# V of the next batch computed in the second half-step into a buffer of its own, with the norm and projection work of a fused attention and expert kernel re-placed around it

**Trace summary.** How to read it: one execution, slowest core, us unless ns; L and a number is a source line. 1 busy time by engine, 2 the same in 40 slices (tenths; PEclk the granted TensorE clock), 3 DMA queues, 4 the chain that set the end, 5 groups by cost and what they waited for, 6 DMA issues and landing times. The chain is left out here.

```text
span 1157.0 us, 23579 instructions
## 1 busy us (share of the span) xinstructions
PE 966.6 (84%) x7465; PEld 801.6 (69%) x7465; DVE 598.3 (52%) x1500; ACT 570.6 (49%) x1127; POOL 480.6 (42%) x688
## 2 busy tenths in 40 slices
PE   6857899998999998989840799999989999999930
PEld 1435676666666676667520699999989999999930
DVE  5545566657666776656432344444544354544324
ACT  2303556455555555464610555565655565655515
POOL 5141415343425253422133645445445544544523
PEclk9988999999999999999975799999999999999975
DMA  6082536374553536254511622433424242232246
GB/s 145 18 173 88 129 74 166 74 164 92 121 134 91 144 77 153 61 142 81 180 42 47 164 37 49 115 73 82 112 46 109 46 81 37 47 46 38 50 89 224
DMA packets 73205, 111.01 MB, mean 96 GB/s; under 512 B 10688, under 2 KB 56128, under 8 KB 69952
## 3 DMA queue, kind: packets, MB, share of 16 engines
q1 hardware_dynamic: 51696, 85.39, 29.3%
q0 software_dynamic: 17296, 20.79, 11.1%
q10 hardware_dynamic: 4160, 4.19, 1.1%
HBM read 67.29 MB, written 40.70 MB: 93 GB/s over the span
## 5 line engine op out<-in xcount | busy, mean ns | idle before, releaser
L842 DVE TENSOR_REDUCE mx<-sm 128x1 f32<-128x512 f32 (+2 forms) x384 | 180.2, 505 | 122.6 <-PE sm L1205 121.8
L689 ACT ACTIVATE probs<-st 128x512 f32<-128x512 f32 x320 | 187.4, 598 | 104.1 <-PE st L1218 92.1
L1659 ACT ACTIVATE hT<-ph,b_s 128x256 f32<-128x256 f32 x296 | 124.7, 475 | 132.3 <-PE ph L1594 130.7
L1608 PE MATMUL py<-w_hi,hT_hi 128*128 128x256 f32 x592 | 171.4, 289 | 14.9 <-issue 11.8
L1727 DVE TENSOR_TENSOR hT_lo<-hT,hT_hi 128x512 fp32r<-128x512 f32 x148 | 102.1, 690 | 149.3 <-ACT hT_hi L1662 149.2
L1594 PE MATMUL ph<-xT_hi,w_hi 128*128 128x256 f32 x592 | 169.5, 286 | 2.6 <-DVE xT_lo L1706 2.6
L1594 PE MATMUL ph<-xT_lo,w_hi 128*128 128x256 f32 x592 | 169.1, 286 | 0.0
L1594 PE MATMUL ph<-xT_hi,w_lo 128*128 128x256 f32 x592 | 168.9, 285 | 0.0
L1608 PE MATMUL py<-w_hi,hT_lo 128*128 128x256 f32 x592 | 168.4, 285 | 0.0
L1608 PE MATMUL py<-w_lo,hT_hi 128*128 128x256 f32 x592 | 168.3, 284 | 0.0
L1205 PE MATMUL sm<-ks,qs 112*128 112x512 f32 (+3 forms) x512 | 155.1, 370 | 0.0
(11 more groups left out here) (203 smaller groups left out, 1804.2 us busy)
## 6 DMA issues: line engine op xcount, KB each, us to landing
scratch_qk<-early SPq DMA_DIRECT2D x32, 512.0 KB, 2.8
early<-in_w SPq DMA_DIRECT2D x16, 1024.0 KB, 5.2
qs<-scratch_qk SPq DMA_DIRECT2D x32, 256.0 KB, 3.9
ks<-scratch_qk SPq DMA_DIRECT2D x32, 256.0 KB, 5.8
early<-in_x SPq DMA_DIRECT2D x8, 512.0 KB, 5.9
qs<-scratch_qk SPq DMA_DIRECT2D x32, 128.0 KB, 4.6
ks<-scratch_qk SPq DMA_DIRECT2D x32, 128.0 KB, 5.2
xb<-in_x SPq DMA_DIRECT2D x8, 512.0 KB, 7.0
```

The lines of the kernel that those rows point to most:

```text
L689: nc.scalar.activation(probs[:, q, JOBS * (pair % 2) + j, :], st[n % ST_BANKS][:, :], ACT.Exp).then_inc(st_free, 1)
L842: ins = nc.vector.tensor_reduce(mx[:, 2 * pair + a, t:t + 1], bank[:, at:at + cols], AX.X, ALU.max)
L1608: ins = nc.tensor.matmul(py[h][:, 0:D], lhs[:, f, cols], rhs[e % 2][:, f, :], start=(f == 0 and n == 0), stop=(f == FC - 1 and n == 2))
L1659: nc.scalar.activation(hT[:, f, :], ph[i][:, f % 2, :], ACT.Relu, bias=b1_s[:, e, f:f + 1], scale=1.0).then_inc(h_ready, 1)
```

**Timings so far.**

- median of 3 runs: 1156.45 us (1152.86 to 1161.38)
- profiled execution, its own time: 1158.89 us
- span of its profile: 1157.0 us
- TensorE matmul busy: 966.6 us (84%)
- VectorE busy: 598.3 us (52%)
- ScalarE busy: 570.6 us (49%)
- GpSimd busy: 480.6 us (42%)
- granted TensorE clock, mean: 0.94

**Reference program.**

```python
# x: (8, 512, 256), 16 heads of 16, 8 experts, top 2
mu, var = mean(x), mean((x - mu)**2)
xn = (x - mu) * rsqrt(var + 1e-5) * gamma + beta
q, k, v = xn @ Wq.T + bq, xn @ Wk.T + bk, xn @ Wv.T + bv      # split into heads
attn = einsum('bhnd,bhmd->bhnm', q, k) / 4 + rel              # rel: interpolated 32x32 bias
attn = softmax(where(mask, -inf, attn))                       # causal
out = einsum('bhnm,bhmd->bhnd', attn, v) @ Wo.T + bo
x1 = layernorm(x + out)
gate = x1 @ W_gate                                            # top 2 of 8 experts
x2 = layernorm(x1 + mean over experts of mask * (relu(x1 @ W1 + b1) @ W2 + b2))
```

**Patch.**

- V of the next batch is projected in jobs 9 and 11 of the second half-step and copied by ScalarE into `v_next`, a buffer of its own over the region of `wv_s`. At the start of the next batch one ScalarE copy (`v_moved`) brings it into `vaug`; the first `values` wait for it (`v_ready`). The two `project_v` at the batch boundary are gone.
- The rows of batch b + 2 are transposed in jobs 14 and 16 of the second half-step instead of those of b + 1 in jobs 2 and 3 of the first.
- Q and K projections stand in jobs 5, 7 and 4, 7 instead of 7, 9 and 5, 8; the row statistics, means and first guess of the norms one or two jobs earlier; positions and slots one job earlier; three rank operations of VectorE behind the negation of the maxima.
- The two leading `query_scores` of a half-step are issued behind `transpose_max` and ahead of the last `values` of the half-step before, instead of behind these.
- Stores and row loads of Q and of K are waited for apart (a semaphore each).
- At the start, `wo`, `bo` and `wg` are loaded early, and the bias product with `wo` is made ahead of the first scores; TensorE no longer waits for the list constants ahead of the first half-step, but behind it.

```diff
-STEP_GEN = (6, 4)
+STEP_GEN = (3, 7)
-QK_AT = ((7, 9), (5, 8))
+QK_AT = ((5, 7), (4, 7))
-VALUES_LEFT_AT = 0
+V_AT = (9, 11)
-X_AT = (2, 3)
-LAST_COLUMNS_AT = 4
-ROWS_AT = (6, 8)
+FIRST_X_AT = (1, 2)
+X_AT = (14, 16)
+LAST_COLUMNS_AT = 3
+ROWS_AT = (4, 6)
-MORE_X1_COLUMNS_AT = 2
-COLUMNS_AT = 5
+MORE_X1_COLUMNS_AT = 3
+COLUMNS_AT = 7
-POSITIONS_AT = 11
-X1_AT = (17, 18, 19)
-X1_MORE_AT = 0
+POSITIONS_AT = 10
+X1_AT = (17, 18)
+X1_MORE_AT = (0, 1)
-STATS_AT = (0, 1, 2, 6)
+STATS_AT = (0, 1, 2, 3)
-PARTS_AT = (4, 5)
-MEANS_AT = 7
-ROWS_OUT_AT = (8, 10)
-ROW_STATS_AT = (9, 11)
-ROW_MEANS_AT = 12
-GUESS_AT = 13
+FIRST_PARTS_AT = (3, 4)
+PARTS_AT = (16, 18)
+MEANS_AT = 5
+ROWS_OUT_AT = (6, 8)
+ROW_STATS_AT = (7, 9)
+ROW_MEANS_AT = 10
+GUESS_AT = 11
-RANKS_AT = 11
-TOTALS_AT = 12
-SLOTS_AT = 13
-SHARES_AT = 14
-MASKS_AT = 15
-RANK_SHARES_AT = 16
-WEIGHTS_AT = 18
-RANK_SLOTS_AT = 19
+SLOTS_AT = 12
+RANKS_AT = 13
+TOTALS_AT = 14
+SHARES_AT = 15
+MASKS_AT = 16
...
+        v_next = part(2048, 1024, "p (a t h d) -> p a t h d", a=2, t=NT, h=HH)
...
+            def v_moved(b):
+
+                act.wait_ge(gen_free, v_gen(b - 1) + 2).then_inc(act_wait_apart, 1)
+                nc.scalar.copy(vaug[:, :, :, :, 0:DH].rearrange("p a t h d -> p (a t h) d"),
+                               v_next[:, :, :, :, :].rearrange("p a t h d -> p (a t h) d")).then_inc(v_ready, 1)
...
-            def step(b, half, post, more):
+            def step(b, half, post, more, more_x):
                 un = 2 * b + half
-                g = FIRST_GEN + GEN * b + half * STEP_GEN[0]
+                if half == 0 and post:
+                    v_moved(b)
                 for n in range(UJOBS):
...
+                    if more and half and n in V_AT:
+                        j = V_AT.index(n)
+                        v_out(j, v_gen(b) + j, v_next)
+                    if more_x and half and n in X_AT:
+                        high_part(x_gen(b), X_AT.index(n))
...
                 if ahead:
-                    neg_out(un + 1, max_gen(g, half, more))
+                    neg_out(un + 1, max_gen(b, half, more, more_x))
                 if half and post:
+                    rank_shares()
+                    rank_weights(b - 1)
+                    rank_slots()
                     indices()
...
+            pe.wait_ge(lists_w_in, 48)
+            pe.wait_ge(bias_ready, 4)
+            for c in range(DC):
+                ins = nc.tensor.matmul(po[:, 0:D], bvb[:, c, :], wo_s[:, c, :], start=(c == 0), stop=(c == DC - 1))
+            ins.then_inc(bo_in, 1)
...
             transpose_max(0, PROLOGUE_GEN - 1)
-            pe.wait_ge(lists_consts, LISTS_CONSTS)
-            pe.wait_ge(lists_w_in, 48)
-            pe.wait_ge(bias_ready, 4)
-            for c in range(DC):
-                ins = nc.tensor.matmul(po[:, 0:D], bvb[:, c, :], wo_s[:, c, :], start=(c == 0), stop=(c == DC - 1))
-            ins.then_inc(bo_in, 1)
...
-                for n in range(LEAD):
-                    query(n)
                 pe.wait_ge(max_in, 16 * (un + 1))
...
                 if ahead:
-                    transpose_max(un + 1, max_gen(g, half, more))
+                    transpose_max(un + 1, max_gen(b, half, more, more_x))
+                if more:
+                    leading(b, half)
                 values(un, half, 1, po_at(b, post, f"v{half}1"))
-                if half and more:
-                    project_v(0, g + 3)
```

More of the change, by code:

```diff
@@ L311, in attention @@
         split_step, split_ready = sem("split_step"), sem("split_ready")
-        scr_out = [sem(f"scr_out{i}") for i in range(2)]
+        scr_out = [[sem(f"scr_out{i}{j}") for j in range(2)] for i in range(2)]
         rows_in = [[sem(f"rows_in{i}{j}") for j in range(2)] for i in range(2)]
+        v_ready = sem("v_ready")
         st_ready, st_free = sem("st_ready"), sem("st_free")
@@ L327, in attention @@
         block = ctx.enter_context(nc.Block())
-        CONSTS = 11
-        LISTS_CONSTS = 20
+        CONSTS = 12
+        LISTS_CONSTS = 19
         WEIGHTS = 9
@@ L343, in guessed_at, with step_gen, qk_gen, v_gen @@
             return 2 * LN_STEPS + LN_MORE * (b + 1)
[L345 to L349, removed]
+        def step_gen(b, half):
+            first = isinstance(b, int) and b == 0 and half == 0
+            last = isinstance(b, int) and b == B - 1
+            return FIRST_GEN + GEN * b + half * STEP_GEN[0] + (0 if first or last else DC)
+        def qk_gen(b, half):
+            first = isinstance(b, int) and b == 0 and half == 0
+            return step_gen(b, half) + (DC if first else 0)
+        def v_gen(b):
+            return step_gen(b, 1) + 2
+        def x_gen(b):
+            return step_gen(b, 1) + 4 if not isinstance(b, int) or b >= 0 else FIRST_GEN
+        def max_gen(b, half, more, more_x):
+            if not more:
+                return step_gen(b, half)
+            if half and more_x:
+                return x_gen(b) + 2
+            return v_gen(b) + 2 if half else qk_gen(b, 0) + 2
         @block.sync
         def _(sp):
-            sp.sem_inc(scr_out[1], 32)
+            for a in range(2):
+                sp.sem_inc(scr_out[1][a], 16)
             sp.sem_inc(x1_out, 32)
@@ L372, in _ @@
                          mt_r[:, :, :].bitcast(F32).to_broadcast([2 * S, H, N])).then_inc(ks_rel, 16)
+            sp.wait_ge(consts, 1)
+            for dst, src in ((wo_s[:, :, :], w["wo"].rearrange("(k p) o -> p k o", p=P)),
+                             (bo_s[:, 0, :], w["bo"].partition_broadcast(P)),
+                             (wg_s[:, :, 0:E], w["wg"].rearrange("(k p) e -> p k e", p=P))):
+                sp.dma_start(dst, src).then_inc(lists_w_in, 16)
             def load_x(b):
@@ L377, in load_x, with store_split, stored, load_rows @@
                              ).then_inc(x_in, 16)
[L379 to L387, removed]
+            def store_split(b, half, a):
+                sp.wait_ge(split_ready, 2 * (2 * b + half) + a + 1)
+                sp.dma_start(scratch_qk[half, a].rearrange("t p n -> p t n"), qsp[:, a, :, :].bitcast(F32)
+                             ).then_inc(scr_out[half][a], 16)
+            def stored(b, half, a):
+                sp.wait_ge(scr_out[half][a], 16 * (b + 1 + half)).then_inc(sp_wait_apart, 1)
+            def load_rows(b, half, part, sides):
                 heads = slice(HH // 2 * part, HH // 2 * (part + 1))
@@ L392, in load_rows @@
                 at = QK_AT_ROW
-                for dst, src in ((qs[at:at + 2 * DH], q_parts), (qs[at + 2 * DH:at + 3 * DH], q_parts[0:DH]),
-                                 (ks[at:at + DH], k_parts[0:DH]), (ks[at + DH:at + 3 * DH], k_parts)):
-                    sp.dma_start(dst[:, half, heads, :].bitcast(F32), src[:, heads, :]).then_inc(rows_in[half][part], 16)
+                of = (((qs[at:at + 2 * DH], q_parts), (qs[at + 2 * DH:at + 3 * DH], q_parts[0:DH])),
+                      ((ks[at:at + DH], k_parts[0:DH]), (ks[at + DH:at + 3 * DH], k_parts)))
+                for side in sides:
+                    for dst, src in of[side]:
+                        sp.dma_start(dst[:, half, heads, :].bitcast(F32), src[:, heads, :]
+                                     ).then_inc(rows_in[half][part], 16)
             def load_max(g, half):
@@ L422, in step @@
                 if more:
[L423 to L427, removed]
+                    store_split(b + 1, half, 0)
+                    sp.wait_ge(st_ready, UJOBS * un + UJOBS // 2).then_inc(sp_wait_apart, 1)
+                    stored(b + 1, half, 0)
+                    load_rows(b + 1, half, 0, (0,))
+                    store_split(b + 1, half, 1)
+                    stored(b + 1, half, 1)
+                    load_rows(b + 1, half, 0, (1,))
                 if half == 0:
@@ L430, in step @@
                 if more or half == 0:
-                    load_max(max_gen(g, half, more), 1 - half)
+                    load_max(max_gen(b, half, more, more_x), 1 - half)
                 if more:
                     sp.wait_ge(st_ready, UJOBS * (un + 1))
-                    load_rows(b + 1, half, 1)
+                    load_rows(b + 1, half, 1, (0, 1))
             for half in range(2):
-                store_split(0, half)
-                sp.wait_ge(scr_out[half], 32 * (1 + half))
+                for a in range(2):
+                    store_split(0, half, a)
                 for h in range(2):
-                    load_rows(0, half, h)
+                    for a in range(2):
+                        if h == 0:
+                            stored(0, half, a)
+                        load_rows(0, half, h, (a,))
             load_max(PROLOGUE_GEN - 1, 0)
@@ L443, in _ @@
             sp.wait_ge(lists_consts, LISTS_CONSTS)
[L444 to L447, removed]
             for dst in (rows, acc):
@@ L455, in _ @@
                     step(b, half, True, True, True)
-            for b in (B - 3, B - 2):
-                for half in range(2):
```

(121 more changed lines are left out.)

38 lines of the change are left out of this document (14 added, 24 removed).

**After the run.** The edit saved 1.2% of the run time.

| | before | after |
|---|---|---|
| median | 1154.65 us (1152.61 to 1161.38) | 1141.59 us (1139.49 to 1143.47) |
| ratio, 95% interval | | 0.9876 (0.983 to 0.9923) |
| profiled execution, its own time | 1158.89 us | 1140.85 us |
| span | 1157.0 us | 1139.0 us |
| TensorE, VectorE, ScalarE busy | 966.6, 598.3, 570.6 us | 968.9, 595.9, 571.6 us |

The changed kernel is 1.24% faster by the ratio, about 14 us; the two medians lie 13 us apart. The work of the engines is the same within 3 us; idle time of TensorE went. The two traces lie 18 us apart, more than the medians, as the traced execution of the kernel before took 1158.89 us, 4 us above its median. All of the 18 us is there at the last maxima of attention: VectorE negates them at 558.54 us before and at 540.53 us after.

A forecast was written before the change was run, and what follows sets the result against it. The prediction took TensorE as the bound in attention, busy 59.1 of 65 us. From 1156.45 us it subtracted 6 for the start and 8.4 for 7 batches at net 1.2, giving 1142 us, between 1130 and 1154.

The forecast's parts named there:

- 1.2 us from each of seven batches: Attention loop: net gain per further batch, 2.6 us of waits gone less 1.4 us of new ones; 8.4 us in all.
- TensorE is the bound, and only its idle time can be won: Attention phase: TensorE busy 59.1 of 65 us, no matmul removed, so at most 5.9 us a batch plus the start's idle.
- The start, 6 us: Ahead of the first scores: moving the 6.28 us wait for wo and 2.04 us bias product wins 5 to 7 us.
- The waits that go, 2.6 of 3.4 us a batch: Seven further batches: waits for x1 1.1, slots 0.8, last exponentials 0.8, low part 0.7 us; about 2.6 us go.
- two leading score jobs in the gap: TensorE's wait for the last exponentials: two leading score jobs now lie in it, so its 0.8 us was counted as movable.
- The waits that come, 1.4 us a batch for the DMA of the maxima and the copy of V: Batch boundary: maxima's DMA loses the V projection as cover, ScalarE copies V before first exponentials; together 1.4 us lost a batch.

**Why the time was right and half of its reasons were not.**

The change was forecast at 1142 us (1130 to 1154), as 6 us from the start and 1.2 us from each of seven batches. It measured 1141.59 us against 1154.65, ratio 0.9876 (0.983 to 0.9923). That the two agree to half a microsecond is luck: four executions of the changed kernel spread over 4 us and four of the kernel before over 9 us, the start measured 1.5 us less than forecast and a traced batch 0.7 us more. A batch is timed here at full clock, from the maxima at the middle of one batch to those at the middle of the next.

**TensorE is the bound, and only its idle time can be won: right.** A batch had 57.4 us of TensorE in 62.80 us before, and 57.2 us in 60.88 us after.

**The start, 6 us: the right wait; 4.5 us were measured.** Ahead of the first scores by key TensorE stood for 6.28 us until wo had come. With wo loaded early and the bias product ahead of the first scores, and nothing else changed, the kernel took 1152.88 us, 4.5 us less (ratio 0.9961; 2.1 to 6.8 us). The sum left out what follows. The first scores started 6.5 us earlier, with the granted clock at 0.50, the lower of its two levels (1.2 GHz of 2.4), and the maxima behind them came only 3.1 us earlier: TensorE was busy 2.6 us longer for the same scores, at a mean clock of 0.81 instead of 0.94, and idle 0.9 us longer, as VectorE stood for 4.73 us until input rows had come. The maxima after these came 3.5 and 4.1 us earlier than in two kernels that start like the kernel before. Against the trace of the kernel before itself it is 6.0 us, but in that trace this half-step has a fall of the clock and a longer wait for the DMA of the maxima, which those two kernels don't have.

**The waits that go, 2.6 of 3.4 us a batch: right in the sum.** The waits for the slots (0.8 us), the last exponentials (0.8 us) and the low part of the transposed rows (0.7 us) are gone from the steady batch. That for x1 was expected to go and went from 1.0 to 0.8 us only. The reason given for the exponentials, two leading score jobs in the gap, doesn't hold as a gain: with these jobs put back behind the values the batch took 60.97 us instead of 60.88.

**The waits that come, 1.4 us a batch for the DMA of the maxima and the copy of V: the step that failed.** Neither appears in the steady batch. The DMA of the maxima is issued 0.3 us after the negation, and the leading scores and the values (2.36 us) cover it. The copy stands where TensorE has other work:

```profile
391.87 0.28 DVE L894 TENSOR_SCALAR negm<-pg 32x128 fp32r<-32x128 f32 x1 [0.54 <-PE pg L1268]
...
392.18 0.52 SPq L427 DMA_DIRECT2D qs<-negm  x1
392.41 2.36 PE L1279 MATMUL po<-probs,vaug 128*32 128x512 f32 x32
...
394.70 0.23 PE L1236 MATMUL st<-mask_k,idb 128*128 128x128 bf16 x1
...
395.33 1.05 ACT L707 COPY vaug<-early 128x1024 f32<-128x1024 f32 x1
```

That is the changed kernel at a batch boundary: from the end of the values to the first scores by key no idle time is shown. With the copy made twice the batch was 60.56 us; the whole kernel then took 1147.55 us (ratio 0.9914, 0.9881 to 0.9947), and whether the copy has a part in that stays open. What came instead were 0.8 us for the rows of K and 0.5 us more for the normalised heads. The two errors of the forecast (1.4 us that didn't come, 1.3 us that weren't expected) are alike in size by luck, which is why its net (1.2 us) is not far from the measured 1.9 us. Seven times 1.9 us and the start come to 18 us, as the two traces lie apart, but the medians lie 13 us apart: not every execution keeps all of it, and where the rest goes isn't shown.

**Which part of the change makes the gain: not seen.** The forecast took the waits as four separate ones that add up, and the runs showed that they don't. Changing only the order of positions, slots and rank operations in the kernel before took the batch from 62.80 to 60.96 us and the time to 1146.25 us (ratio 0.9903, 0.9865 to 0.994). Changing V, the transposed rows, projections, norms and row loads without these took it to 61.03 us and 1146.81 us (ratio 0.99, 0.9882 to 0.9917). Both together, with the start, have 60.97 us with the leads behind the values, and 60.88 us ahead of them. The stretch in which they overlap, in the second half-step of the kernel before:

```profile
391.59 0.74 DVE L842 TENSOR_REDUCE mx<-sm 128x1 f32<-128x384 f32 x2
...
392.39 0.28 PE L1194 MATMUL sm<-mask_q,idb 128*128 128x256 bf16 x1 [0.49 <-DVE mx L842]
...
392.47 0.19 DVE L931 TENSOR_REDUCE tot<-expm 128x4 f32<-128x32 f32 x1
...
392.78 0.69 DVE L842 TENSOR_REDUCE mx<-sm 128x1 f32<-128x512 f32 x1
393.39 0.18 DVE L960 TENSOR_TENSOR slot<-po,ebase 128x32 f32<-128x32 f32 x1
393.49 0.17 DVE L962 TENSOR_REDUCE tied<-po 1x1 f32<-1x32 f32 x1
...
393.71 2.36 PE L1237 MATMUL po<-probs,vaug 128*32 128x512 f32 x32 [0.80 <-DVE tied L962]
```

In jobs 11 to 13 of the second half-step VectorE is behind: ranks, totals and slots stand between its maxima, and TensorE waits 0.49 us for a bank of scores and then 0.80 us for the bank `po`, which the slots still hold. With positions and slots a job earlier and the ranks and totals behind the slots, the slots are read before that backlog: the two waits are gone, and that ahead of the transposition of the maxima falls from 0.9 to 0.3 us. With V projected in jobs 9 and 11, TensorE has about 3 us more work of its own in this half-step (28.8 us instead of 25.7), most of it ahead of these values, and VectorE catches up; in that kernel the slots are read 1.0 us before the values start:

```profile
387.36 0.17 DVE L1008 TENSOR_REDUCE tied<-po 1x1 f32<-1x32 f32 x1
...
388.48 2.36 PE L1284 MATMUL po<-probs,vaug 128*32 128x512 f32 x32
```

The page "PSUM — Partial Sum Buffer" of the Trainium skill (section "Engine vs sequencer instructions") says that "ScalarE/VectorE/GpSimdE queues are strict FIFO"; the trace agrees: the matmuls that the slots read (`positions`) had ended at 390.8 us, and the slots start at 393.39 us, as the operations that stand ahead of them in VectorE's queue end.

**The main cause, then:** the gain of 14 us is the start (4.5 us when done alone) and the loop (about 11 us when done alone), where VectorE's backlog in jobs 11 to 13 made TensorE wait 0.80 and 0.49 us and a batch 62.8 us; either of the two edits makes it 61 us. Putting only the last three rank operations behind the maxima did not (1157.17 us, ratio 0.999, 0.9971 to 1.0009; 62.53 us a batch), so within the first edit the gain comes from the order of positions, slots, ranks and totals. With V and the rest already moved, that edit as a whole only made one half-step 0.64 us shorter and the other 0.58 us longer. The leading scores ahead of the values bring nothing: put back, the kernel took 1138.49 us (ratio 0.9849, 0.9812 to 0.9887), with a batch of 60.97 us. That the overlap comes from the backlog is read from the traces; no run changed the backlog by itself. For the moves of V and the rest it is only a part: they also took away the waits for the exponentials, the low part and some of x1 (1.7 us) and brought others of 2.1 us, and which of the moves does what wasn't tried.

**What to carry to other kernels.**

Waits of one engine on another that lie close together are often one backlog: before adding their prices, look in the timeline for what stands ahead of the awaited instruction in its own queue, and try first whether another order of the small instructions in that queue is enough, before work is moved between stages. When instructions are put ahead of something to fill a gap, check that their own inputs are there earlier than those of what they overtake; here the leading scores traded a wait of 1.1 us for one of 0.8 us, and in one shorter half-step they waited 3.57 us for their rows. And when a stretch of two traces is compared, look at the same stretch in a third kernel that doesn't touch it: here 2.6 us that seemed to be won by the start were won as well by two kernels with the old start.

**What was not expected of the hardware.**

- The granted clock fell to its lower level for about 4 us in some half-steps of attention, with TensorE busy through nearly all of it. In the kernel before it fell at the values that start at 246.49 us, behind a wait of 0.83 us, and the half-step took 30.91 instead of 29.24 us; the same values at 310.95 us, behind the same wait of 0.83 us, ran at full clock. With the leads put back, no such drop is in the trace between 104 and 560 us (clock 1.00), and none with only the three rank operations moved. What brings it about in one and not in the other isn't shown.
- In the changed kernel VectorE and ScalarE both stood still from about 223.3 to 227 us, with scores of TensorE ready; then TensorE waited 2.90 us for the maxima, the clock fell to 0.50 behind that (228 to 233 us), and the half-step took 34.99 us against 30.48 us of its like. The profile names no releaser in the kernel. The lines (timeline of the changed kernel):

```profile
226.93 0.69 DVE L886 TENSOR_REDUCE mx<-sm 128x1 f32<-128x512 f32 x1 [3.68 <-remote]
227.00 2.20 ACT L729 ACTIVATE probs<-st 128x512 f32<-128x512 f32 x4 [3.77 <-remote]
```

Such single stretches of 3 to 4 us are as large as some of the effects above, which is why the comparison goes by the steady batch and by intervals of several runs.
